# Slot numbers of a top-k router: tile sums by a VectorE scan, and three parts of two experts

## The edit

The picks are stored with the tile index innermost, for each expert first the "greater" and then the "equal" ones. A scan on VectorE sums them along the 32 values of an expert (the constant `first` is 0 at the first of each 32, and restarts the sum). The prefix is then two products: `tri`, now -1 on and below the diagonal and 0 above, with the picks, and ones with the sums. This includes the total of the "greater" picks, which was added by an operation of its own. The slot numbers are made in three parts of two experts, not two of three. The candidates of step 0 are written ahead of the wait for the router's products. One dense down product moves behind the prefix.

```diff
-DENSE_EARLY = 7
-PARTS = 2
+DENSE_EARLY = 5
+PARTS = 3
...
-        picks = sb("picks", [P, 2, TILES + 1, EXPERTS], BF16)
+        picks = sb("picks", [P, EXPERTS, 2, TILES], BF16)
+        picks_sum = sb("picks_sum", [P, EXPERTS, 2, TILES], BF16)
...
+            dve.wait_ge(load["kbits"], 16)
+            chain.step(V.tensor_copy(cand_hi.rearrange("p e k -> p k e"), step_bits(0)))
+            chain.step(V.memset(hit_hi[0][:, :, 0:1], 0.0))
             dve.wait_ge(router_psum, 1)
...
-                if s == 0:
-                    chain.step(V.tensor_copy(tried_k, step_bits))
-                    chain.step(V.memset(base, 0.0))
-                else:
+                if s > 0:
...
-            V.tensor_tensor(picks[:, 0, 0:TILES, :], weight[:, :, :], limit, ALU.is_gt).then_inc(picks_ready, 1)
-            V.tensor_tensor(picks[:, 1, 0:TILES, :], weight[:, :, :], limit, ALU.is_equal).then_inc(picks_ready, 1)
+            picked = picks[:, :, :, :].rearrange("p e k t -> p k t e")
+            V.tensor_tensor(picked[:, 0, :, :], weight[:, :, :], limit, ALU.is_gt).then_inc(picks_ready, 1)
+            V.tensor_tensor(picked[:, 1, :, :], weight[:, :, :], limit, ALU.is_equal).then_inc(picks_ready, 1)
             dve.wait_ge(picks_ready, 2)
-            chain.step(V.tensor_scalar(pos_far[:, :, :, :], picks[:, :, 0:TILES, :], -4096.0, 4096.0 - BELOW, ALU.mult, ALU.add))
+            V.tensor_tensor_scan(picks_sum[:, :, :, :].rearrange("p e k t -> p (e k t)"), ksm("first"),
+                                 picks[:, :, :, :].rearrange("p e k t -> p (e k t)"), 0.0, ALU.mult,
+                                 ALU.add).then_inc(picks_summed, 1)
+            chain.step(V.tensor_scalar(pos_far[:, :, :, :], picked, -4096.0, 4096.0 - BELOW, ALU.mult, ALU.add))
             chain.settle()
             dve.wait_ge(prefix_ready, 1)
-            pre = bank[5][:, 0:2 * (TILES + 1) * EXPERTS].rearrange("p (k t e) -> p k t e", k=2, t=TILES + 1)
-            chain.step(V.tensor_tensor(pos_k[:, :, :, :], pre[:, :, 0:TILES, :], pos_far[:, :, :, :], ALU.add))
-            chain.settle()
-            chain.step(V.tensor_tensor(pos_k[:, 1, :, :], pos_k[:, 1, :, :],
-                                       pre[:, 0, TILES:TILES + 1, :].to_broadcast([P, TILES, EXPERTS]), ALU.add))
+            pre = bank[5][:, 0:2 * TILES * EXPERTS].rearrange("p (e k t) -> p k t e", e=EXPERTS, k=2)
+            chain.step(V.tensor_tensor(pos_k[:, :, :, :], pre, pos_far[:, :, :, :], ALU.add))
...
-            chain.step(onehot(onehot_b, 1, 1))
-            own(0)
-            chain.settle()
-            numbers(1)
-            slots(0)
-            onehot(onehot_a, 0, 1).then_inc(onehot_ready, 1)
+            for part in range(1, PARTS):
+                chain.step(onehot(onehot_b, 1, part))
+                own(part - 1)
+                chain.settle()
+                numbers(part)
+                slots(part - 1)
+                onehot(onehot_a, 0, part).then_inc(onehot_ready, 1)
...
-                if STEPS - TPB <= s:
+                if STEPS - TPB <= s < STEPS - 1:
                     dense_down(0, s - (STEPS - TPB))
...
-            pre = bank[5][:, 0:2 * (TILES + 1) * EXPERTS].rearrange("p (k t e) -> p k t e", k=2, t=TILES + 1)
-            nc.tensor.matmul(pre, ksm("tri"), picks[:, :, :, :], start=True, stop=True)
-            for t in range(TILES):
-                last = nc.tensor.matmul(pre[:, :, t + 1:TILES + 1, :], ksm("ones"),
-                                        picks[:, :, t:t + 1, :].to_broadcast([P, 2, TILES - t, EXPERTS]),
-                                        start=False, stop=True, skip_group_check=True)
-            last.then_inc(prefix_ready, 1)
+            pre = bank[5][:, 0:2 * TILES * EXPERTS].rearrange("p (e k t) -> p e k t", e=EXPERTS, k=2)
+            nc.tensor.matmul(pre, ksm("tri"), picks[:, :, :, :], start=True, stop=False)
+            pe.wait_ge(picks_summed, 1)
+            nc.tensor.matmul(pre, ksm("ones"), picks_sum[:, :, :, :], start=False, stop=True).then_inc(prefix_ready, 1)
             dense_up(DENSE_UPS - 1)
-            for t in range(TPB, DENSE_EARLY):
+            for t in range(TPB - 1, DENSE_EARLY):
                 dense_down(0, t)
...
-            slots_of(0)
-            place(0)
-            dense_down(0, DENSE_EARLY)
-            slots_of(1)
-            place(1)
-            for t in range(DENSE_EARLY + 1, TILES):
+            for part in range(PARTS):
+                slots_of(part)
+                place(part)
+                dense_down(0, DENSE_EARLY + part)
+            for t in range(DENSE_EARLY + PARTS, TILES):
                 dense_down(0, t)
...
-    put(csm, CSM, "tri", p[:, None] < ke[None, :])
+    put(csm, CSM, "tri", -1.0 * (p[:, None] >= ke[None, :]))
+    put(csm, CSM, "first", np.arange(2 * TILES * EXPERTS)[None, :] % (2 * TILES) > 0)
```

More of the change, by code:

```diff
@@ L71 @@
 CSUM, CSUM_W = columns(sum0=P, sum1=2 * 32, spread0=4 * P, spread1=4 * P)
-CSM, CSM_W = columns(tri=P, ones=P, neg0=4 * P, neg1=2 * P)
+CSM, CSM_W = columns(tri=P, ones=P, first=2 * TILES * EXPERTS, neg0=4 * P, neg1=2 * P)
 C16, C16_W = columns(iota_a=PART_ROWS, iota_b=PART_ROWS, token=TILES * PART_ROWS, place=8 * P)
@@ L111, in build @@
         dense_ring = bank[0], bank[1], bank[6], bank[7]
+        ids_bank = bank[6], bank[5], bank[6]
+        place_bank = bank[7], bank[2], bank[7]
         dense_bank = (bank[3], bank[4], bank[0], bank[1]), (bank[7], bank[2], bank[0], bank[1])
@@ L211, in build @@
         words = TILES * PART_ROWS // 2
-        onehot_at = [(0, words), (TPB * SEQ - 2 * words, TPB * SEQ - words)]
+        onehot_at = [(first, first + words) for first in (0, 4 * words, 6 * words)]
         onehot_a, onehot_b = ([probs_all[:, :, :].rearrange("p a n -> p (a n)")[:, onehot_at[part][i]:onehot_at[part][i] + words]
@@ L303, in build @@
         above_ready, counted = sem("above_ready"), sem("counted")
-        picks_ready, prefix_ready = sem("picks_ready"), sem("prefix_ready")
+        picks_ready, picks_summed, prefix_ready = sem("picks_ready"), sem("picks_summed"), sem("prefix_ready")
         onehot_ready = sem("onehot_ready")
@@ L931, in _ @@
             chain.step(P_.memset(eps[:, :], EPS))
-            chain.step(P_.memset(picks[:, :, TILES, :], 0.0))
             chain.step(P_.memset(m_t[1][:, :], 0.0))
@@ L1181, in _, with step_bits @@
                 dve_normalise(x_mid, 1, t)
+            def step_bits(s):
+                upper = s < UPPER_STEPS
+                return (kbits[:, s * 8:(s + 1) * 8].bitcast(I16)[:, 1:16:2] if upper else
+                        kbits[:, s * 8:(s + 1) * 8])[:, :, None].to_broadcast([P, 8, EXPERTS])
+            dve.wait_ge(load["kbits"], 16)
+            chain.step(V.tensor_copy(cand_hi.rearrange("p e k -> p k e"), step_bits(0)))
+            chain.step(V.memset(hit_hi[0][:, :, 0:1], 0.0))
             dve.wait_ge(router_psum, 1)
@@ L1196, in _ @@
             dve.wait_ge(weight_ready, 1)
-            dve.wait_ge(load["kbits"], 16)
             chain.step(V.tensor_copy(weight_hi[:, :, :], weight[:, :, :].bitcast(BF16)[:, :, 1:2 * EXPERTS:2]))
@@ L1209, in _ @@
                 base = found[s % 2][:, :, 0:1]
-                step_bits = (kbits[:, s * 8:(s + 1) * 8].bitcast(I16)[:, 1:16:2] if upper else
-                             kbits[:, s * 8:(s + 1) * 8])[:, :, None].to_broadcast([P, 8, EXPERTS])
                 tried_k = tried.rearrange("p e k -> p k e")
-                if s == 0:
-                    chain.step(V.tensor_copy(tried_k, step_bits))
-                    chain.step(V.memset(base, 0.0))
-                else:
+                if s > 0:
                     chain.step(V.tensor_tensor(tried_k, base.bitcast(bits_type).rearrange("p e o -> p o e")
-                                               .to_broadcast([P, 8, EXPERTS]), step_bits, ALU.bitwise_or))
+                                               .to_broadcast([P, 8, EXPERTS]), step_bits(s), ALU.bitwise_or))
                 chain.settle()
@@ L1274, in own @@
                 dve.wait_ge(ids_place_psum, 2 * part + 1)
-                V.tensor_tensor(ids[:, part, :], bank[6 - part][0:PART_ROWS, 0:PART_ROWS], k32("expert")[0:PART_ROWS, :],
+                V.tensor_tensor(ids[:, part, :], ids_bank[part][0:PART_ROWS, 0:PART_ROWS], k32("expert")[0:PART_ROWS, :],
                                 ALU.mult).then_inc(ids_slots_ready, 1)
@@ L1281, in slots @@
                 V.tensor_copy(slot_token[:, :].rearrange("p (h e) -> p h e", h=HALVES)[:, :, PER * part:PER * (part + 1)],
-                              bank[7 - 5 * part][:, 0:HALVES * PER].rearrange("p (h e) -> p h e", h=HALVES)
+                              place_bank[part][:, 0:HALVES * PER].rearrange("p (h e) -> p h e", h=HALVES)
                               ).then_inc(ids_slots_ready, 1)
@@ L1288, in _ @@
             onehot(onehot_a, 0, 0).then_inc(onehot_ready, 1)
-            chain.step(onehot(onehot_b, 1, 1))
-            own(0)
-            chain.settle()
```

(13 more changed lines are left out.)

## The program it belongs to

```python
xf = x.reshape(n_tok, h)                 # 2048 x 128
logits = xf @ Wr + br                    # 2048 x 8
Sm = softmax(logits, axis=-1)
G_t, idx_t = top_k(Sm.T, k)              # k = 2048 // 8 = 256 for each expert
G, idx = G_t.T, idx_t.T
tokens = xf[idx]
group = arange(E) // GS
mid = silu(einsum('keh,ehf->kef', tokens, W_up[group]) + b_up[group])
out = einsum('kef,efh->keh', mid, W_down) + b_down
y = zeros_like(xf).at[idx].add(G[..., None] * out)
```

## Baseline

| what | value |
|---|---|
| time, 3 runs | 208.51, 206.86, 208.22 us; median 208.22 |
| the profiled execution's own time, its span | 208.81 us, 207.0 us |
| granted TensorE clock, mean | 0.991 of full speed |
| busy: PE, DVE, ACT, POOL | 181.2, 133.8, 71.5, 91.3 us |
| gathers, POOL L982 | 12, 965 ns each; first starts at 103.39 |
| scatters, POOL L996 | 12, 1273 ns each; first starts at 119.58 |
| first candidates in the chain, DVE L1214 and L1215 | 0.03 and 0.03 us, from 73.05 |

### Profiler output for the unedited kernel

The page is one execution under the profiler, slowest core; times in us unless marked ns, Lnnn a source line. Parts: engine busy times, 40 slices in busy tenths (PEclk is TensorE's granted clock), DMA queues, the critical chain, the costliest instruction groups (busy, mean ns, idle before and its releaser), DMA issues.

```text
span 207.0 us, 3823 instructions
## 1 busy us (share of the span) xinstructions
PE 181.2 (88%) x1449; PEld 127.6 (62%) x1457; DVE 133.8 (65%) x398; ACT 71.5 (35%) x156; POOL 91.3 (44%) x133
## 2 busy tenths in 40 slices
PE   4798899999998977799799999999988988979970
PEld 4664335556497844367698799999533436355860
DVE  0788787969266486776864012438689585964694
ACT  2222625353623443222100555304035426345340
POOL 4074789160505720000077667870007474356570
PEclk9999999999999999999999999999999999999996
DMA  5999999941100310000012211489300000000014
GB/s 134 403 378 441 405 420 322 302 141 45 42 15 13 91 13 2 3 0 0 3 40 54 59 50 38 38 232 309 112 2 0 0 3 0 0 3 0 2 51 152
DMA packets 17153, 22.34 MB, mean 108 GB/s; under 512 B 3664, under 2 KB 13392, under 8 KB 16624
## 3 DMA queue, kind: packets, MB, share of 16 engines
q1 hardware_dynamic: 15120, 19.68, 26.8%
q0 software_dynamic: 1440, 1.62, 4.4%
q10 hardware_dynamic: 576, 0.81, 1.2%
HBM read 16.01 MB, written 6.09 MB: 107 GB/s over the span
## 4 chain that ended last, share of the span: by engine, by line
PE 41%; DVE 26%; POOL 13%; issue 8%; DMA 7%; ACT 2%; DVEq 0%; ACTq 0%; POOLq 0%; SPq 0%
POOL y L996 6%; POOL probs L982 6%; PE bank L519 5%; PE bank L621 4%; DVE m_max L800 4%; PE bank L559 4%; PE bank L612 4%; PE bank L1480 3%; DMA w_up<-y 3%; DVE stats L858 3%; DMA ctx_rows<-in_ctx 3%; PE bank L605 3%; PE bank L576 3%; PE bank L491 2%; PE bank L566 2%
## 5 line engine op out<-in xcount | busy, mean ns | idle before, releaser
L982 POOL DMA_INDIRECT probs<-dispatch_rows,slot_token x12 | 11.6, 965 | 32.6 <-DVE slot_token L1281 29.3
L800 DVE TENSOR_REDUCE m_max<-bank 128x16 f32<-128x512 f32 x24 | 15.4, 686 | 8.5 <-PE bank L535 8.2
L899 POOL TENSOR_SCALAR ln_v<-moments 128x4 f32<-128x4 f32 x10 | 1.9, 194 | 41.4 <-DVE moments L861 41.3
L519 PE MATMUL bank<-xn_t,w_att 128*128 128x512 f32 x32 | 16.7, 636 | 1.7 <-ACT xn_t L715 1.5
L996 POOL DMA_INDIRECT y<-xn_t,slot_token x12 | 15.3, 1273 | 5.5 <-DVE xn_t L1311 3.1
L753 ACT ACTIVATE probs<-bank 128x512 f32<-128x512 f32 x24 | 13.0, 593 | 6.2 <-PE bank L566 3.4
L715 ACT ACTIVATE xn_t<-bank 128x512 f32<-128x512 f32 x16 | 9.5, 594 | 15.8 <-PE bank L491 15.8
L559 PE MATMUL bank<-q_t,k_bd 32*128 32x512 f32 (+1 forms) x48 | 13.8, 640 | 0.0
L1409 PE MATMUL bank<-xn_t,w_up 128*128 128x512 f32 x24 | 13.2, 631 | 0.0
L1311 DVE TENSOR_SCALAR xn_t<-bank,probs 128x128 f32<-128x128 f32 x12 | 3.7, 347 | 13.8 <-PE bank L1559 13.8
L1421 PE MATMUL bank<-w_down,x_add 128*128 128x128 f32 x64 | 12.6, 278 | 0.0
(11 more groups left out here) (165 smaller groups left out, 439.0 us busy)
## 6 DMA issues: line engine op xcount, KB each, us to landing
y<-zero SPq DMA_DIRECT2D x3, 1024.0 KB, 26.1
w2t<-in_w2t SPq DMA_DIRECT2D x1, 2048.0 KB, 13.3
w<-in_w SPq DMA_DIRECT2D x1, 2048.0 KB, 17.7
w_down<-in_w_down SPq DMA_DIRECT2D x1, 1536.0 KB, 24.4
x_in<-in_x SPq DMA_DIRECT2D x4, 256.0 KB, 6.8
dispatch_rows<-xn SPq DMA_DIRECT2D x4, 256.0 KB, 2.4
xn<-y SPq DMA_DIRECT2D x1, 1024.0 KB, 5.2
probs<-y SPq DMA_DIRECT2D x2, 512.0 KB, 4.9
```

Source lines behind the costliest of these rows:

```text
L519: return nc.tensor.matmul(dst[:, :], w_att[L.a][:, (W_Q, W_QS)[i], :], rhs, start=True, stop=True)
L800: nc.vector.tensor_reduce(m_max[:, i * per:(i + 1) * per, 0:L.heads], ring[u % 3][:, :].rearrange("p (j h k) -> p j h k", j=per, h=L.heads ...
L982: P_.indirect_dma_start(rows[:, e * HALVES + h, :], None, dispatch, bass.IndirectOffsetOnAxis(ap=slot_token[:, c:c + 1].bitcast(U32), axis ...
```

## Expected

TensorE's arrival was taken to bound the rewritten stretch: a third round and moved product against a shorter prefix, 0.5 us later, less 0.1 to 0.4 us for early candidates, summed to 0 to +0.3 us; 208.1 us, range 206.4 to 209.2.

## Measured

Slower: a run takes 1.2% more time than it did.

| | kernel before | changed kernel |
|---|---|---|
| median (runs) | 208.37 us (4) | 211.26 us (4) |
| range | 206.86 to 208.71 | 209.51 to 212.67 |
| ratio, 95% interval | | 1.0121 (1.0077 to 1.0165) |
| the profiled execution: time, span, mean granted clock | 208.81, 207.0 us, 0.991 | 210.56, 208.8 us, 0.998 |
| PE, DVE, POOL busy | 181.2, 133.8, 91.3 us | 182.6, 134.7, 91.2 us |

The changed kernel is slower by 1.2%. The medians hold all runs, while every ratio in this text leaves out those more than 1.5% above the fastest of their kernel, here the one of 212.67 us. In a second set, of 7 runs, it took 210.06 us against 208.04 us, ratio 1.0113 (1.0073 to 1.0153).

A forecast was written before the change was run, and what follows sets the result against it.

The forecast's parts named there:

- That TensorE leads and not the gathers: Before the first scatter into y: TensorE's arrival at the first expert's down product counts; GpSimd's finished gathers wait about 1 us.
- The time on the other side: Scatters follow the gathers, or TensorE's thirteen products fit earlier gaps: full 2.1 us gained, 206.1 us; faster by over 1%: 0.14.
- That the wait for the prefix ends 0.9 us sooner: On VectorE before the slot numbers: two products and a 0.4 us scan end the 1.38 us wait about 0.9 us sooner.
- The slot numbers were forecast 1.8 us earlier: On VectorE: shorter prefix wait, no 0.3 us addition and smaller tiles bring the first slot numbers some 1.8 us earlier.
- The count of TensorE's list: TensorE up to the first transpose: last round ends near 104.1, thirteen dense products of 0.68 us reach 112.9, 0.5 us later.
- early candidates: First candidates of the threshold search, made during an idle stretch, give 0.1 to 0.4 us back.
- The smaller one-hot tiles: On VectorE at the slot numbers: three tiles at two thirds of the width, from 0.69 us each, save about 0.6 us.

## Review

### Why the prediction was wrong

The time was forecast as 208.1 us, no change, in a range of 206.4 to 209.2 us, with a chance of 0.08 for slower by over 1%. It is 211.26 us, 1.2% slower.

Times below that are called earlier or later are counted from the start of the last count.

**The main cause.** TensorE works through a list of products in a fixed order. The part of it between the first one-hot tiles and the first transpose of gathered rows grew by 2.51 us, from 11.38 to 13.89 us, and the one-hot tiles came only 0.74 us earlier, so the expert products and all that TensorE does behind them start 2.51 - 0.74 = 1.77 us later. 1.17 us of the growth is the third round of slot numbers: with three parts alone on the kernel before, the same stretch took 12.56 us, 1.18 more. The other 1.34 us is two dense products of 0.67 us that stood ahead of the one-hot tiles and now stand behind them, while TensorE waits 0.97 and 0.44 us for the picks and the scan and 0.55 us for the one-hot tiles. Taking 1.79 us of dense products out of the list brought the first transpose and the first scatter back by 1.79 us, with slot numbers and gathers where they were.

**How much of it reaches the end.** Of the 1.77 us, 0.65 us fell into a reserve at the end of TensorE's list, and the attention layer behind starts 1.12 us later. With three parts alone the list was 0.50 us late and that layer 0.03 us. From the last count to the end of the span the profile after takes 1.1 us more than the one before. That both spans differ by 1.8 us (208.8 against 207.0) is chance: the other 0.66 us lies ahead of the last count, where two profiles of the same changed kernel differ by 0.46 us as well. The timed loss is 1.6 to 3.4 us (0.8 to 1.7%), which is more than 1.1. These two profiles leave about 0.5 us of it at the least without a cause, which stays open.

**That TensorE leads and not the gathers** was right. GpSimd's wait ahead of the first scatter grew from 1.26 to 3.82 us while its first gather came 0.77 us earlier. The forecast had the delay pass to the scatters; in the profile after, it passes through the end of TensorE's own list, and the results of the scatters were back only 0.55 us later. The time on the other side, 206.1 us if the scatters followed the gathers, was never near: the fastest run took 209.51 us.

**That the wait for the prefix ends 0.9 us sooner** is the step that failed. It took the picks (the comparisons that mark each expert's tokens) as before and the scan as 0.4 us. From the first comparison of the picks to the addition of the prefix it was 2.20 us and is 2.44: 0.24 us later, a miss of 1.14 us. Two sizes were off. The comparisons now write two-byte values 64 bytes apart, and took 1.30 us from the first start to the next operation where they took 0.52, which is 0.78 us of the miss; the forecast put this term at nothing, with no reason given. From there to the addition it took 1.14 us where it took 1.68, so 0.54 us less and not 0.9, which is the other 0.36 us: the scan over 256 values took 0.69 us, 0.29 us over its estimate. With the comparisons alone turned back to the order of memory they took 0.39 and 0.37 us. The Trainium skill, page SBUF — State Buffer, section "Door 1: The DMA port swizzle", says that accesses stay at full rate only while they hit the same 16-byte line, which for two-byte types means strides up to 8 values; the trace agrees in kind, with 0.72 us at a stride of 32 values against 0.39 us for adjacent ones. The slot numbers were forecast 1.8 us earlier by these terms and came 0.77 us earlier, from 8.43 to 7.66 us after the last count began.

**The count of TensorE's list** was right in its number of products and wrong in its start. It put the end of the last round near 104.1 us and thirteen products behind it, to 112.9 us. In the profile after, the last count starts 0.66 us later than before (94.54 against 93.88); with that taken off, the last round ended at 106.05 - 0.66 = 105.4 us and the first transpose came at 114.2: thirteen products, 8.8 us, as forecast, and a start that had been put 1.3 us too early. Of that, 1.06 us is the late slot numbers (0.74 us earlier at the first one-hot product, not 1.8). The forecast's own terms account for the rest: the end of the last round before, 104.29 us, less 1.8 us and with a round of 1.2 us and a product of 0.68 us is 104.4 us. It comes to 104.1 only with the early candidates taken off, and these were then given back a second time. Its last steps don't add up either: 0.5 us less 0.1 to 0.4 us is 0.1 to 0.4 us, not 0 to 0.3, and on 208.22 us that gives 208.3 to 208.6 us, not 208.1. These are small beside the miss.

**The smaller one-hot tiles** gave what was forecast: 0.42 us each where they took 0.69 us, and 0.67 us in all when three parts were tried alone (0.6 forecast).

**The early candidates** gave 0.05 us, not 0.1 to 0.4: from the copy of the weights to the first comparison of candidates it was 0.76 us and is 0.71, as the candidates had been written while the copy of 0.67 us ran. More was to be had only where that copy was quick: with the scan alone, and with three parts alone, it took 0.23 us and the whole stretch 0.26 us.

**The range** was too tight at the top. It allowed 1.1 us above the forecast, though the forecast had two new or changed operations without a row of their own, the scan and the turned comparisons, and an error in either passes on to the rounds behind them (with the comparisons 0.60 us shorter, the second round came 0.60 us earlier too). The part that couldn't be read from the profile before is the clock. In 3 of 11 runs of the changed kernel the mean granted clock was 0.982 or less, and where a profile caught it, the clock stood at half during and after the rounds and the first transpose came 2.71 us later still. The clock isn't what made the forecast wrong: with TensorE's waits filled with dummy products all six runs had a mean clock over 0.99, and the kernel still took 210.41 us.

### What to carry to other kernels

Where an engine's order is fixed in the program, a shortcut on another engine pays only if the list between the two meeting points grows by less than the shortcut saves: count the list from the released instruction to the next one that someone waits for, and put as much independent work ahead of the wait as fits. Here a product of 0.67 us put into a wait of 0.97 us moved nothing, and behind the wait it takes its 0.67 us. Follow the list to its very end as well: its delay reached the next layer there, and not by the scatters that were watched, and it had 0.65 us to spare. Splitting a stage into more parts to start a consumer earlier costs the producer a round for each part, here 1.2 us of TensorE for 0.7 us on gathers that had over a microsecond of slack. When a layout is turned for the benefit of one operation, the one that writes it has to be priced anew: here 0.78 us more for the two comparisons.

### What the runs showed of the hardware

- A comparison of 128 x 128 f32 values to bf16 took 0.29 us where it writes adjacent values in the order in which it reads, 0.39 us where it writes runs of 16 adjacent values and reads 32 bytes apart, and 0.72 us where each two-byte value goes 64 bytes from the last. Two of the last kind in a row took 1.27 us together, where two of the first took 0.48 us.
- A scan over 256 bf16 values took 0.69 us, where an addition of as many f32 values took 0.42 us and a scaling of as many bf16 values 0.35 us.
- VectorE's copy of the weights (128 x 128) took 0.67 us in seven of nine profiles and 0.23 us in two. In all nine it started 0.51 us after the first of a pair of GpSimd memsets. In the seven the pair took 1.10 us and the copy ended 0.08 us after it; in the two the pair took 1.19 or 1.20 us. That either engine held up the other is inferred from these times, and no run shows what decides which.
- The granted clock fell from 1.0 to 0.50 (2.4 to 1.2 GHz) in three profiles with no product of TensorE waiting longer than 0.97 us in the stretch ahead of it. In the profile of the second set it fell near 104 us, after waits of 0.97, 0.44, 0.55 and 0.27 us among narrow products (32 columns, and 4 columns), and came back in the middle of unbroken dense products. Pairs of 128-column f32 products took 0.64 us there and 0.39 us at full clock. The Trainium skill, page TensorE: Matmul & The Clock Gate, section "A second HAM failure mode: psum-queue depth-cycling", tells of a kernel whose short pauses between groups of products were enough to let the clock swing; the traces agree, in that no long pause preceded the fall. That the short waits caused it isn't shown: with them filled, none of six runs had a mean clock under 0.992.
- The same instructions at the same distances kept full clock in one profile of the changed kernel and lost it in another. The three profiles with the fall had a mean granted clock of 0.980 or 0.981, all others 0.991 or more. In the list of runs such a mean is a hint and no proof: at 0.982 one run of the changed kernel took 209.51 us, its fastest.
